# Second attention of a two-layer transformer block: unrolled loop, four heads per period in row and column strips

**Profiler page.** How to read it: one execution, slowest core, us unless ns; L and a number is a source line. 1 busy time by engine, 2 the same in 40 slices (tenths; PEclk the granted TensorE clock), 3 DMA queues, 4 the chain that set the end, 5 groups by cost and what they waited for, 6 DMA issues and landing times.

```text
span 1170.0 us, 18128 instructions
## 1 busy us (share of the span) xinstructions
PE 1037.5 (89%) x6073; PEld 729.0 (62%) x6073; DVE 433.1 (37%) x937; ACT 287.6 (25%) x702; POOL 248.7 (21%) x301
## 2 busy tenths in 40 slices
PE   4477889989999999999999889999999999937992
PEld 2254434436777777677777676776776776626881
DVE  3444571331111111111111245458667667561112
ACT  1021000101211121221121224345435435501220
POOL 2101047401111111111111132232232232101012
PEclk9787799998999999999999985999999999967996
DMA  6843906017999999999999730211211211244894
GB/s 233 263 162 126 385 13 206 2 36 235 355 341 351 340 351 341 346 346 352 347 344 340 244 98 24 74 35 56 73 55 34 73 55 34 58 154 142 314 315 143
DMA packets 78769, 228.07 MB, mean 195 GB/s; under 512 B 10492, under 2 KB 14928, under 8 KB 78104
## 3 DMA queue, kind: packets, MB, share of 16 engines
q1 hardware_dynamic: 44320, 151.99, 37.7%
q0 software_dynamic: 13216, 36.28, 10.4%
q10 hardware_dynamic: 21208, 39.48, 9.3%
HBM read 188.58 MB, written 39.14 MB: 195 GB/s over the span
## 4 chain that ended last, share of the span: by engine, by line
PE 68%; DVE 6%; issue 6%; DMA 4%; POOL 3%; ACTq 2%; ACT 2%; POOLq 0%; DVEq 0%; SPq 0%
PE ps L876 21%; PE ps L886 18%; PE ps L813 6%; PE ps L987 5%; PE ps L996 5%; PE ps L954 5%; PE ps L965 4%; DMA area_q<-in_ctxT 2%; ACTq L711 2%; PE ps L1056 2%; PE ps L1039 2%; DVE xn L1132 1%; POOL area_t L588 1%; POOL chi L597 1%; DVE nmax L1435 1%
## 5 line engine op out<-in xcount | busy, mean ns | idle before, releaser
L876 PE MATMUL ps<-area_t,area_w 128*128 128x128 f32 (+1 forms) x2160 | 247.6, 275 | 0.0
L876 PEld LDWEIGHTS ps<-area_t,area_w 128*128 128x128 f32 (+1 forms) x2160 | 243.0, 183 | 0.6 <-issue 0.6
L886 PE MATMUL ps<-area_w,area_t 128*128 128x512 f32 (+1 forms) x480 | 219.5, 593 | 0.0
L1223 DVE COPY area_t<-ps 128x512 f32<-128x512 f32 x84 | 58.1, 692 | 374.3 <-PE ps L813 374.2
L563 POOL DMA_INDIRECT area_t<-xrows,idcur x84 | 79.5, 946 | 456.5 <-DVE idcur L1225 380.4
L886 PEld LDWEIGHTS ps<-area_w,area_t 128*128 128x128 f32 (+1 forms) x480 | 85.1, 191 | 76.6 <-issue 76.5
L671 ACT ACTIVATE area_t<-ps 128x512 f32<-128x512 f32 x80 | 47.8, 597 | 178.4 <-PE ps L886 178.4
L954 PE MATMUL ps<-area_h,area_s 128*128 128x448 f32 (+1 forms) x192 | 81.3, 585 | 7.2 <-DVE area_h L1341 6.7
L813 PEld LDWEIGHTS ps<-ident,area_h 112*125 112x125 f32 (+1 forms) x416 | 55.9, 201 | 46.2 <-ACT area_h L763 22.0
L665 ACT ACTIVATE area_t<-ps 128x256 f32<-128x256 f32 x80 | 30.6, 383 | 213.4 <-PE ps L876 213.3
L763 ACT ACTIVATE area_h<-ps,nmax 112x375 f32<-112x375 f32 x128 | 72.1, 573 | 39.7 <-DVE nmax L1435 39.7
(11 more groups left out here) (212 smaller groups left out, 1214.9 us busy)
## 6 DMA issues: line engine op xcount, KB each, us to landing
area_w<-in_w SPq DMA_DIRECT2D x70, 704.0 KB, 5.8
area_w<-in_w SPq DMA_DIRECT2D x70, 512.0 KB, 4.9
yrows<-area_t ACTq DMA_DIRECT2D x80, 256.0 KB, 6.3
area_w<-in_w2l SPq DMA_DIRECT2D x70, 192.0 KB, 6.5
yrows<-zeros ACTq DMA_DIRECT2D x1, 10752.0 KB, 30.2
area_w<-in_gate SPq DMA_DIRECT2D x10, 704.0 KB, 5.1
area_w<-in_up SPq DMA_DIRECT2D x10, 704.0 KB, 6.7
area_w<-in_ctxT SPq DMA_DIRECT2D x8, 750.0 KB, 17.4
```

The lines of the kernel that those rows point to most:

```text
L876: last = pe.matmul(bank[(2, 6)[n] + z][0:w, j * P:(j + 1) * P], w1[:, z, n, c * I + c0:c * I + c0 + w], xgT[:, z, c * P:(c + 1) * P], star ...
L886: last = pe.matmul(bank[4 + z], hT[0:w, z, j * P:(j + 1) * P], rhs, start=(j == 0), stop=(j == 2))
```

**Old kernel.**

| | before |
|---|---|
| time, median of 3 runs | 1169.34 us |
| the profiled execution: its time, its span | 1171.81 us, 1170.0 us |
| TensorE busy | 1037.5 us (89%) |
| VectorE, ScalarE, GpSimd busy | 433.1, 287.6, 248.7 us |
| TensorE busy, 180 to 640 us (routed experts) | 452.54 of 460 us |
| TensorE busy, 760 to 820 us; 820 to 880 us (second attention) | 56.02 and 57.37 of 60 us |
| granted TensorE clock, whole span | 0.926 |

**Task.**

```python
def _L1_xattn_ref(x, cond, wq, bq, wkv, bkv, wp, bp):
    q = _qdq(x) @ _qdq(wq).T + bq              # x is the layer norm of the stream
    kv = cond @ wkv.T + bkv
    k, v = jnp.split(kv, 2, axis=-1)
    ...
    attn = softmax(einsum('bnhd,bmhd->bhnm', q, k) * scale)
    o = einsum('bhnm,bmhd->bnhd', attn, v).reshape(B, N, C)
    return _qdq(o) @ _qdq(wp).T + bp           # _qdq: rounded to int8 steps, per row
x = x + _L0_xattn_ref(_layernorm(x), ctx, mask)
x = x + _L0_ffn_ref(_layernorm(x), ...)        # 64 experts, the best 6 of each row, and a shared one
x = x + _L1_xattn_ref(_layernorm(x), ctx, ...)
x = x + _L1_ffn_ref(_layernorm(x), ...)        # 8 experts, the best one of each row
```

**Change tried.** The hardware loop is gone: all batches are written out, on all engines. A period now handles four heads: their four score matmuls stand one behind another, each in its own strip of rows and its own bank (2 to 5), and so do their mixes, each in its own strip of columns. Maxima, transposes and copies still go by pairs. The key, value and query projections of the next batch no longer form a stretch of their own: one chunk of keys and one of values stand in each period, and the pieces of the batch before as well. All of them use bank 7, so each waits until the one before has been copied out. The context and its high and low parts have two buffers, split by GpSimd alone; values have two buffers; score matmuls have 375 columns and not 376; the bias is added by GpSimd; expert rows are gathered with their indices directly. TensorE's side, cut:

```diff
-                def scores(g):
-                    if g >= 2:
-                        pe.wait_ge(s.p_ready, H * b + 2 * (g - 1))
-                    for j in range(2):
-                        n, q = divmod(2 * g + j, HPC)
-                        last = pe.matmul(bank[2 + 2 * (g % 2) + j][0:S, 0:ME], ...)
+            def scores(b, n):
+                pe.wait_ge(s.k_copied, DC * b + n + 1)
...
+                    pe.wait_ge(s.p_ready, H * b + HPC * n)
+                for q in range(HPC):
+                    last = pe.matmul(bank[2 + q][0:S, 0:M], qf[q * DH:(q + 1) * DH, n, :], kh[q * DH:(q + 1) * DH, n, :],
+                                     start=True, stop=True)
...
+            def turn(b, n, pair):
+                pe.wait_ge(s.p_ready, H * b + HPC * n + 2 * pair + 2)
+                if b or n or pair:
+                    pe.wait_ge(s.pT_copied, PAIRS * b + 2 * n + pair)
+                for j in range(2):
+                    last = transposes(pr[:, 2 * pair + j, :], bank[j][0:MP, :], MC, MP)
...
+            def mix(b, n):
+                pe.wait_ge(s.pT_copied, PAIRS * b + 2 * n + 2)
...
+                for c in range(MC):
+                    for q in range(HPC):
+                        h = HPC * n + q
+                        last = pe.matmul(bank[6][q * DH:(q + 1) * DH, n * S:(n + 1) * S], ...)
...
+                    key_chunk(b + 1, 1)      # second period of batch b
+                if inside:
+                    mix(b, 0)
+                if following:
+                    pe.wait_ge(s.k_copied, DC * (b + 1) + 2)
+                    value_chunk(b + 1, 1)
+                if inside:
+                    turn(b, 1, 0)
+                if past:
...
+                    turn_quantised(b - 1)
+                if inside:
+                    scores(b, 2)
+                if past:
+                    project(b - 1)
+                if inside:
+                    turn(b, 1, 1)
...
-            with pe.Fori(1, B - 1) as b:
-                batch(b, True, True)
-            batch(B - 1, True, False)
-            for piece in range(len(LATE)):
-                late(B - 1, piece)
+            for b in range(-1, B + 1):
+                batch(b)
```

VectorE's order in a batch, cut:

```diff
+                if following:
+                    combine(b + 1, 0, 3)
+                if past:
+                    take_mixed(b - 1)
+                if inside:
+                    maxima(b, 1, 0)
+                    maxima(b, 1, 1)
+                if past:
+                    quantise_mixed(b - 1)
+                if following:
+                    combine(b + 1, 3, L0.K)
+                    variance(b + 1, 1)
...
+                if following:
+                    quantise_rows(b + 1)
+                if past:
+                    late_rows(b - 1)
+                if following:
+                    take_turned_queries(b + 1)
+                if inside:
+                    maxima(b, 3, 0)
```

More of the change, by code:

```diff
@@ L325, in build @@
         w2l = area_w.take(96, 2 * D).rearrange("p (z w) -> p z w", z=2)
+        area_w.at = DC * ME
+        ctxT1[1] = area_w.take(P, DC * ME).rearrange("p (c m) -> p c m", c=DC)
         ctxT0 = area_w.again().take(P, Z * DC * M).rearrange("p (z c m) -> p z c m", z=Z, c=DC)
@@ L343, in build @@
         cx = area_a.again().take(MP, Z * MC * D).rearrange("p (z c d) -> p z c d", z=Z, c=MC)
+        area_a.at = DC * 2 * D
+        bpb = area_a.take(S, D)
+        bvb = area_a.take(S, D)
         area_a.again()
@@ L505, in _ @@
             load_tiles(L0)
[L506 to L511, removed]
+            sp.wait_ge(s.tiles_through, 1)
+            sp.dma_start(ctxT1[1][:, :, 0:M], a["ctxT"][1]).then_inc(s.ctxT1[1], 16)
+            for b in range(2, B):
+                sp.wait_ge(s.k_ps, DC * (b - 1))
+                sp.wait_ge(s.v_ps, MC * (b - 1))
+                sp.dma_start(ctxT1[b % 2][:, :, 0:M], a["ctxT"][b]).then_inc(s.ctxT1[b % 2], 16)
+            sp.wait_ge(s.k_ps, DC * B)
+            sp.wait_ge(s.v_ps, MC * B)
             load_tiles(L1)
@@ L609, in _ @@
             gather_tiles(L0)
+            split_context(0)
             results_stored(L0)
+            pool.wait_ge(s.tiles_turned, 1)
             gather_results(0)
[L612 to L626, removed]
+            pool.wait_ge(s.att_w_loaded, 16 * 4)
+            for b in range(-1, B + 1):
+                if b + 2 < B:
+                    split_context(b + 2)
+                if b + 1 < B:
+                    rsqrt(early_norm(b + 1), 1)
+                if b + 2 < B:
+                    gather_results(b + 2)
+                if b >= 1:
+                    rsqrt(late_norm(b - 1))
+                if b + 1 < B:
+                    add_bias(b + 1)
             gather_tiles(L1)
@@ L732, in _ @@
             tiles(L0)
             act.nop().then_inc(s.tiles_through, 1)
[L735 to L744, removed]
@@ new lines, in exps, with copy_turned @@
+            def exps(b, n, pair):
+                act.wait_ge(s.max_ready, PAIRS * b + 2 * n + pair + 1)
+                if b or n:
+                    act.wait_ge(s.pT_ps, PAIRS * b + 2 * n + pair - 1)
+                for q in (2 * pair, 2 * pair + 1):
+                    h = HPC * n + q
+                    act.activation(pr[:, q, :], bank[2 + q][0:S, 0:M], ACT.Exp,
+                                   bias=nmax[:, h:h + 1], accum_out=prsum[:, b % 2, h:h + 1]).then_inc(s.p_ready, 1)
+            def copy_turned(b, n, pair):
+                act.wait_ge(s.pT_ps, PAIRS * b + 2 * n + pair + 1)
+                if b or n:
+                    act.wait_ge(s.mixed, HQ * b + n)
+                act.activation(prT[:, 2 * pair:2 * pair + 2, :], ps[0:MP, 0:2, 0:MC * S], ACT.Copy).then_inc(s.pT_copied, 1)
@@ L750, in store_rows, with copy_mixed @@
+            def copy_mixed(b):
+                act.wait_ge(s.mixed, HQ * (b + 1))
+                act.activation(oT, bank[6][:, 0:DC * S], ACT.Copy).then_inc(s.oT_ready, 1)
             def store_rows(b):
                 act.wait_ge(s.xn_ready, B + b + 1)
[L752 to L760, removed]
-                    for j in range(2):
[L762 to L775, removed]
-                    scale_rows(b + 1)
-                    keys(b + 1, 2, DC)
-                    values(b + 1, 0)
-                    for c in range(1, MC - 1):
-                        values(b + 1, c)
@@ L782, in _ @@
-            act.wait_ge(s.att_w_loaded, 16 * 4)
-            act.wait_ge(s.padded, 1)
-            act.wait_ge(s.ctxT1_loaded, 16)
-            for c in range(DC):
-                act.activation(chi[c][:], ctxT1[:, c, :], ACT.Copy).then_inc(s.high_ready, 1)
-            keys(0, 0, DC)
-            for c in range(MC - 1):
-                values(0, c)
-            scale_rows(0)
-            batch(0, False, True)
-            with act.Fori(1, B - 1) as b:
-                batch(b, True, True)
-            batch(B - 1, True, False)
@@ L795, in _, with period @@
-            store_rows(B - 1)
+                act.dma_start(L1.xrows[b * S:(b + 1) * S, :], xn[:, b % Z, :]).then_inc(L1.s.rows_stored, 16)
+            def period(b, n):
+                inside, following, past = 0 <= b < B, b + 1 < B, b >= 1
+                if n and inside:
+                    copy_turned(b, n - 1, 1)
+                elif not n and past:
+                    copy_turned(b - 1, HQ - 1, 1)
+                if inside:
+                    exps(b, n, 0)
+                if following and n < MC:
+                    key_chunk(b + 1, n)
+                if inside:
+                    exps(b, n, 1)
+                if n == 0 and past:
+                    copy_mixed(b - 1)
+                if following and n < MC:
+                    value_chunk(b + 1, n)
+                if following and n == MC:
+                    key_chunk(b + 1, n)
+                if n == HQ - 1 and past:
+                    store_rows(b - 1)
+                if inside:
+                    copy_turned(b, n, 0)
@@ L796, in _ @@
+            act.wait_ge(s.att_w_loaded, 16 * 4)
+            for b in range(-1, B + 1):
+                for n in range(HQ):
+                    period(b, n)
             weigh(L1)
@@ L803, in _ @@
         def _(pe):
-            for sem in (s.shared_ps, s.kv_ps, s.s_ps,
+            for sem in (s.shared_ps,
                         L0.s.up_done, L1.s.up_done, L0.s.down_done, L1.s.down_done):
@@ L980, in _ @@
             tiles(L0)
-            def keys(b, first, end):
-                pe.wait_ge(s.clo_ready, DC * (b + 1))
-                for c in range(first, end):
-                    for k in range(DC):
-                        for n, (x, w) in enumerate(((chi[k], whi), (clo[:, k, :], whi), (chi[k], wlo))):
-                            last = pe.matmul(bank[c][:, 0:ME], w[:, k, c * P:(c + 1) * P], x[:, 0:ME],
-                                             start=(k + n == 0), stop=(k == DC - 1 and n == PARTS - 1))
-                    last.then_inc(s.kv_ps, 1)
@@ L991, in values, with key_chunk @@
```

(271 more changed lines are left out.)

248 lines of the change are left out of this document (91 added, 157 removed).

**Estimate beforehand.** TensorE was taken to bound the second attention. Scores 2.4 and mixes 1.4 us, plus 0.5 less idle, give 4.3 us a batch; seven batches give 30 us, so 1169.3 becomes 1139 us, range 1121 to 1157.

**Effect.** The kernel now needs 4.1% less time.

| | before | after |
|---|---|---|
| time, median of 4 runs | 1169.4 us (1167.18 to 1173.33) | 1121.82 us (1118.38 to 1124.83) |
| ratio to before, 95% interval | | 0.9589, 0.955 to 0.9627 |
| the profiled execution: its time, its span | 1171.81 us, 1170.0 us | 1118.38 us, 1116.6 us |
| TensorE busy | 1037.5 us | 981.7 us |
| VectorE, ScalarE, GpSimd busy | 433.1, 287.6, 248.7 us | 414.7, 282.6, 265.2 us |

The change takes 47.6 us off. Only the second attention changed its length: between 180 and 640 us (routed experts) TensorE is busy for 452.66 us, as before (452.54), and that stage ends at about 668 us in both traces.

A forecast was written before the change was run, and what follows sets the result against it.

The forecast's parts named there:

- TensorE bounds the stage, and its time there is on the path: Second attention: TensorE busy 37.58 of 40 us, so the 3.8 us of its time removed per 41.55 us batch counts.
- Four groups of scores save 2.4 us a batch: Scores in a second-attention batch: one four-head group and six pairs, 5.75 us, become four groups, 3.32 us.
- Four groups of mixes save 1.4 us: Mixes in a second-attention batch: 5.13 us become 3.72, with 0.93 us read for four column strips.
- A net 0.5 us less idle time in a batch: TensorE's 2.5 us idle per batch: projections among heads hide some, bank 7 and VectorE's order open gaps; net 0.5 less.
- Seven batches alike, start unchanged: Second attention: each of seven batches saves 4.3 us, 30 us together; start and end taken as unchanged.
- The last batch gains nothing: Last batch of the second attention: no projections to fill with, stays bound by its softmax round, saving nothing.
- The rival, that each refill of bank 7 is exposed for 8 us a batch: Some eleven 0.74 us ScalarE copies exposed per batch against 3.8 us saved: 1199 us; chance of slower 0.09.

**Why the direction was right and the size too small.**

**The main cause.** The kernel became 47.6 us faster (1169.4 to 1121.82 us) because four heads now run side by side in TensorE's strips where two did, in an order in which TensorE hardly waits. With the new order kept and heads put back to pairs, the kernel took 1152.7 us: the groups of four are worth 31 us there, of which some 7 lie in the last batch, where that kernel's granted clock fell to 0.50. The rest of the change gives 17.5 us, that is the order with its unrolled loop and second buffers, which were not taken apart. The two parts do not simply add. Groups of four written into the old order took 1192.67 us, 22.5 more than before: TensorE, with nothing to fill the longer softmax round, was idle for 4.2 us in 40 there, and its granted clock was 0.94 for 1.00. In that kernel only half of the score groups stayed together, so it is no clean price of the groups.

The forecast was 1139 us, 30 us less than before. The measured time is just inside its range, and only because the misses cancel in part. Between the two profiled executions (53.4 us apart) the seven batches give 40 us by their shorter length, batches 0 and 1 another 21, and 1.8 are left, most of it one slower batch of the old kernel (42.9 us); the later start and the longer last batch take 9.2 back.

**"TensorE bounds the stage, and its time there is on the path": right.** TensorE was busy for 37.58 of 40 us before and is for 38.58 after; a batch went from 41.55 to 35.86 us, of which 4.5 are less work for it and 1.2 less idle time. The Trainium skill, page "TensorEngine Tiling (Array Packing)", section Key Properties, says that different tiles can load weights and multiply in parallel. The trace agrees for four row strips: eight score matmuls of four heads take 0.83 us, four of two heads 0.82.

**"Four groups of scores save 2.4 us a batch": right.** The group's time went from 6.2 to 3.6 us. Putting the scores back to pairs, on top of the mixes, lengthened the batch by 2.4 us, from 36.94 to 39.35.

**"Four groups of mixes save 1.4 us": the direction right, the size too small.** The price of 0.93 us was read from the last two pairs of a batch, whose 24 matmuls were issued one pair behind the other, so that by the code only two column strips can work at a time for most of it. The new code goes through the context chunks outside and the four heads inside, and takes 0.71 us. The group went from 5.6 us a batch before, and 5.4 in the new order by pairs, to 3.1: 2.3 to 2.5 us less. With the mixes alone back in pairs the kernel took 1130.41 us and the batch 1.1 us more, because TensorE's idle time took up the other half.

**"A net 0.5 us less idle time in a batch": too small.** It fell by 1.2, from 2.5 to 1.3 us, although VectorE works for 76% of the time in a strict order. Together the two sizes make a batch 5.7 us shorter, not 4.3, or 10 us in seven batches.

**"Seven batches alike, start unchanged": this step failed.** The forecast gave batches 0 and 1 the same 4.3 us as the others; they lost 22.1 and 10.3. The sign stood in the trace before: its granted clock was 0.74 between 700 and 760 us. In the old kernel TensorE was idle for 3.2 of 8 us while VectorE waited for batch 1's expert rows, its granted clock then fell to 0.50, and batches 0 and 1 took 53.0 and 46.1 us. With 24 meaningless matmuls in that wait the old kernel took 1159.96 us, 10.2 less, with the clock at 1.00 from 700 us to the end of batch 1's heads; two of its ten executions gained nothing. The new order fills the wait with keys and values of batch 1, and its clock stays at 1.00 as well; so about 10 us of the 17.5 that the order gives may be the clock's. That share is carried over from the old order's run and was not isolated in the new one. The page "TensorE: Matmul & The Clock Gate" of the Trainium skill, Part 1, says that the clock is gated by how busy the array has lately been; these two runs agree.

**"The last batch gains nothing": too favourable.** From its first scores to the end the new kernel takes 168.8 us and the old took 165.2. By the code the next four heads' scores need the banks that the last four hold until their exponentials are done, so without projections between them a round of four heads is 5.7 us (scores at 954.19, 959.87 and 965.55 us), where two pairs took 4.7 (scores at 1015.55 and 1020.25 us).

**The rival, that each refill of bank 7 is exposed for 8 us a batch: not so among the heads.** TensorE is idle for 1.3 us a batch in all, with thirteen uses of the bank in it (four chunks of keys, three of values, two for the queries, four for the batch before) and not eleven, as heads stand between a chunk and the next. Where no heads exist yet, every refill shows, in the timeline of the kernel after:

```profile
672.41 0.49 PE L1004 MATMUL ps<-whi,chi_even 128*125 128x512 f32 x1 [0.72 <-ACT area_t L749]
...
676.14 0.44 PE L997 MATMUL ps<-chi_even,whi 128*128 128x376 f32 x1 [0.69 <-ACT area_s L753]
```

It is 0.7 us for each. But the first six chunks lie under the wait for batch 0's expert rows and cost nothing. The first scores come 5.6 us later than before for other reasons. For 2.7 us of it the quantised rows come later: VectorE adds the six expert rows in 6.66 us where it took 4.69, while GpSimd splits the next context (whether that slows it, no run shows). The rest is behind them: the queries, and a last chunk of keys that waits until the queries have left bank 7 and takes 4.13 us at a clock of 0.50 instead of 2.07.

**What to carry to other kernels.**

Small heads side by side in strips paid here where something else filled the longer round that they make, and did not where nothing did: give the group of four and the filler together, and price them together. To price a packed group, look for a row of the old trace that has it, and check in the code that its matmuls alternate between the strips as the new ones will. A wait of a few microseconds ahead of a long stretch of matmuls costs more than itself if the clock falls behind it; look at the granted clock in short stretches behind every wait, and fill the wait with work of the next batch.

**What the runs showed of the hardware.**

- The same 24 matmuls of four heads' mixes (125 rows, 32 columns of weights, 112 wide) took 0.93 us pair behind pair and 0.71 us with the four heads alternating; 12 matmuls of two heads took 0.70. Issued in turn, four column strips cost what two do.
- Twenty-four matmuls without any use made the old kernel 10.2 us faster by the median, and eight of ten executions. In the traced one the granted clock stayed at 1.00 where it had been 0.50 for some 26 us in batch 0 and some 10 in batch 1.
- The clock also fell behind scattered idle times of under 0.9 us each: with groups of four in the old order it was 1.00 from 858 to 862 us, with TensorE busy for 2.55 of those 4 us, and 0.57 from 862 to 866 us. It does not always fall: in the last batch of the changed kernel TensorE was busy for 2.28 of 4 us from 948 and for 2.16 of 4 us from 956 us, and the clock was 1.00 up to 972 us.
